# Gated cross-attention and mixture of experts: the feed-forward of tile 30 is computed between the two passes over the tokens

## Chip, core and metric

The kernel runs on one core of one Trainium2 chip. The metric is the device time of one execution in microseconds, lower is better. A time given for the kernel before is the median of three executions unless it is said to be that of the profiled one.

## What is computed

The input x has 2 sequences (b) of 2048 tokens with 512 features. The reference, cut to what matters:

```python
x = x + tanh(g_xattn) * attention(layernorm(x), ctx)        # 16 heads, 128 context tokens
h = layernorm(x)
shared = (silu(h @ shared_gate) * (h @ shared_up)) @ shared_down        # 512 -> 512 -> 512
coef   = top-2 of softmax(h @ router), other experts 0                  # 8 experts
routed = sum over e of coef[:, e] * ((silu(h @ gate[e]) * (h @ up[e])) @ down[e])   # 512 -> 256 -> 512
x = x + tanh(g_ffn) * (routed + shared)
```

## The kernel before

The 4096 tokens are 32 tiles of 128 rows, numbered so that the even tile 2n holds rows of the first sequence and the odd tile 2n+1 the same rows of the second. `HALF` is 16. Every product with weights is made of three float16 matmuls, high by high, high by low and low by high half (`shared_product`, `shared_down` and `split_product` on TensorE), which stand in for one float32 product. There is no scheduler: each engine's instructions are written out by hand, in the order in which they run on it, with semaphores between the engines. `pipeline` writes the first steps of a loop out, then makes a hardware loop (`Fori`) of the middle, and writes out the last steps. `beside` functions put single pieces of work into written-out steps.

**Pass 1** goes over the 32 tiles: attention, second layernorm, router, top-2. It stores x1 (the attention's result, `x1_dram`, shown as x_rows), the normed rows (`xn_dram`, shown as normed_rows) and, for even tiles alone, the transposed normed rows in two halves (`xt_dram`, shown as normed_transposed). It scatters each token's number into per-expert lists in DRAM (`rows_of` on GpSimd, list_dram, shown as token_of_row). For odd tiles the shared feed-forward is computed within pass 1: an up and a gate product of 48 matmuls each (`shared_product`), Tanh on ScalarE (`shared_tanh`), two VectorE operations (`shared_act`), a high half on ScalarE (`shared_high`), a low half on VectorE (`shared_low_half`), a down product of 12 matmuls (`shared_down`), and a VectorE operation that adds x1 (`shared_base`). For that x1 is fetched back from DRAM (`fetch_x1`), and the sum is stored over it (`store_base`). J27, J29 and J31 are the feed-forwards of the odd tiles 27, 29 and 31.

**The gap** lies between the passes. VectorE computes from the counts of tokens per expert where each of 71 slots begins (`plan`); a slot is 128 tokens of one expert. The remaining two of four chunks of the down weights are split (`down_high` on ScalarE, `down_low` on VectorE), and the last odd feed-forwards are finished. All engines meet at the semaphore `pass1_over`, which has to reach 5, one from each. SyncE gives its one only after the stores of pass 1, the scatters (`rows_out`) and the plan have landed, behind a drain; GpSimd gives its own behind a drain too.

**Pass 2** (`body2`) goes over the 71 slots. SyncE fetches 128 token numbers (line 487), GpSimd gathers these rows (line 613), TensorE transposes them (line 1391) and multiplies (lines 1399 to 1401), 18 matmuls of 512 columns a slot, and ScalarE's queue stores the result (`y_dram`, expert_rows). `beside2(it)` puts the remaining pieces of the gap at step `it` of pass 2: here lie the down product of J31 (TensorE, steps 0 and 1), two down chunks (VectorE, steps 0 and 2), two base sums (VectorE, steps 0 and 5), and on SyncE their stores and the fetch of x1 (steps 3 and 7). `rows_to_slots` (VectorE, step 6) turns list rows into rows of expert_rows.

**Pass 3** (`body3`) goes over 16 pairs n, each an even tile and the odd tile behind it. For the even one the shared feed-forward is computed (96 matmuls of 128 columns, lines 1449 to 1451, then 12 of 512 columns, lines 1459 to 1461, with Silu on ScalarE, line 856). For both, VectorE adds two gathered expert rows each (lines 1353 to 1361) and ScalarE's queue stores the output (line 851). A pair needs seven transfers of 256 KB in and two out. Steps 0 to 5 of pass 3 are written out, steps 6 to 15 are the hardware loop, steps 16 to 19 are written out; pair n's products of up and gate are at step n+1, its down product at step n+2, its sums at step n+3.

## Time and profile before

| what | value |
|---|---|
| three executions | 1111.62, 1119.67, 1120.0 us, median 1119.67 |
| the profiled execution, its own time | 1121.49 us |
| its span in the trace | 1119.2 us |
| TensorE busy | 1034.1 us, 92% of the span |
| VectorE, ScalarE, GpSimd busy | 775.9, 502.7, 423.9 us |
| moved by DMA | 147.3 MB, 132 GB/s over the span |
| mean granted TensorE clock | 0.942 |

TensorE is PE in the profile, and its weight loads, which run beside its matmuls, are PEld. Pass 1 reaches to about 601 us, pass 2 runs from 622 us to about 952 us, pass 3 to the end. A profile gives the busy time of each engine, and the idle time before an instruction with what ended it ("<-"). "issue" is a wait for nothing that the profile shows. The granted clock is a share of 2.4 GHz; 0.5 is the lower of its two levels, 1.2 GHz. Since PE's share is 92%, most idle time of other engines costs nothing; what matters is where PE itself idles or works at the lower clock.

### The profile page before, as it was taken

How to read it: one execution, taken by the hardware profiler on the slowest of the kernel's cores; microseconds unless marked ns; L12 is line 12 of the kernel's file. 1: busy time of each engine (PE TensorE's matmuls, PEld its weight loads, DVE VectorE, ACT ScalarE, POOL GpSimd, SP SyncE). 2: the span in 40 equal slices, each digit the busy share in tenths (PEclk: the TensorE clock that was granted, in tenths of full speed). 3: DMA queues.
4: the chain of work that ended last, by engine and by line, in shares of the span. 5: the costliest groups of instructions: out<-in, count | busy, mean ns of one | idle time of the engine just before them, and what ended most of it. 6: DMA issues, size and time to landing. Idle time of an engine off the chain costs nothing.

```text
span 1119.2 us, 31212 instructions
## 1 busy us (share of the span) xinstructions
PE 1034.1 (92%) x10160; PEld 789.9 (71%) x10161; DVE 775.9 (69%) x2795; ACT 502.7 (45%) x1010; POOL 423.9 (38%) x606
## 2 busy tenths in 40 slices
PE   5889999999999999999985799999999999979896
PEld 4788889988899988889883345555555555767773
DVE  5578789877788888888575476666666666254644
ACT  2356545546566666665442344444444444111110
POOL 4333435545455555555323222222222220245442
PEclk9787889999899999999988799999999999989998
DMA  9502745553444443333244333333333352378785
GB/s 373 199 21 88 238 117 84 102 107 87 52 79 101 105 106 103 80 96 98 82 115 114 104 114 116 119 113 118 116 113 113 116 156 76 106 240 287 239 285 188
DMA packets 76754, 147.30 MB, mean 132 GB/s; under 512 B 20912, under 2 KB 23088, under 8 KB 73872
## 3 DMA queue, kind: packets, MB, share of 16 engines
q1 hardware_dynamic: 46800, 68.11, 24.4%
q0 software_dynamic: 12896, 35.58, 10.9%
q10 hardware_dynamic: 16992, 42.74, 9.8%
q8 instruction: 41, 0.67, 0.3%
q14 instruction: 25, 0.20, 0.1%
HBM read 94.04 MB, written 52.35 MB: 131 GB/s over the span
## 4 chain that ended last, share of the span: by engine, by line
PE 75%; DVE 8%; issue 8%; ACT 4%; POOL 2%; DMA 1%; SPq 0%; another core or an unknown queue 0%; ACTq 0%; DVEq 0%; POOLq 0%
PE bank L1391 10%; PE bank L1399 8%; PE bank L1400 8%; PE bank L1401 8%; PE bank L1499 8%; PE bank L1449 5%; PE bank L1475 5%; PE bank L1451 5%; PE bank L1450 5%; PE bank L1459 2%; PE bank L1461 2%; PE bank L1460 2%; PE bank L1516 2%; PE bank L1514 2%; PE bank L1515 2%
## 5 line engine op out<-in xcount | busy, mean ns | idle before, releaser
L1391 PE MATMUL bank<-ident,arena 128*128 128x128 f32 (+1 forms) x1336 | 183.7, 274 | 17.1 <-DMA arena<-normed_rows,arena 14.4
L1451 PE MATMUL bank<-arena,weights 128*128 128x128 f16 x1024 | 187.7, 226 | 8.4 <-issue 8.2
L1449 PE MATMUL bank<-arena,weights 128*128 128x128 f16 x1024 | 188.0, 226 | 5.3 <-issue 5.2
L1450 PE MATMUL bank<-arena,weights 128*128 128x128 f16 x1024 | 187.8, 226 | 5.1 <-issue 5.1
L1391 PEld LDWEIGHTS bank<-ident,arena 128*128 128x128 f32 (+1 forms) x1336 | 147.1, 144 | 38.5 <-issue 16.1
L613 POOL DMA_INDIRECT arena<-normed_rows,arena x71 | 67.1, 945 | 258.7 <-PE bank L1391 206.7
L570 POOL TENSOR_TENSOR arena<-arena 128x512 f32<-128x512 f32 x96 | 100.9, 1051 | 156.0 <-DVE arena L951 152.0
L1499 PE MATMUL bank<-arena 128*128 128x33 f32 x1024 | 140.1, 283 | 8.8 <-ACT arena L656 7.4
L1499 PEld LDWEIGHTS bank<-arena 128*128 128x128 f32 x1024 | 134.6, 204 | 16.3 <-ACT arena L656 11.7
L951 DVE CUSTOM_DVE_ANT_0 arena<-bank,arena 128x128 f32<-128x128 f32 x512 | 117.0, 285 | 34.6 <-PE bank L1475 30.2
L656 ACT ACTIVATE arena<-bank 128x512 f32<-128x512 f32 x128 | 76.1, 595 | 126.1 <-PE bank L1391 120.8
L1449 PEld LDWEIGHTS bank<-arena,weights 128*128 128x128 f16 x1024 | 103.6, 101 | 16.5 <-issue 10.1
L1450 PEld LDWEIGHTS bank<-arena,weights 128*128 128x128 f16 x1024 | 103.8, 101 | 10.5 <-issue 8.1
L1451 PEld LDWEIGHTS bank<-arena,weights 128*128 128x128 f16 x1024 | 104.0, 102 | 8.2 <-issue 8.2
L1399 PE MATMUL bank<-weights,arena 128*128 x284 | 108.4, 382 | 0.6 <-issue 0.3
L1400 PE MATMUL bank<-weights,arena 128*128 x284 | 108.4, 382 | 0.0
L1401 PE MATMUL bank<-weights,arena 128*128 x284 | 108.2, 381 | 0.0
L1325 DVE TENSOR_SCALAR arena<-bank,arena,w_back 128x512 f32<-128x512 f32 x71 | 57.5, 810 | 54.3 <-PE bank L1401 54.3
L1514 PE MATMUL bank<-arena 128*128 128x128 f16 x512 | 93.5, 227 | 1.5 <-DVE arena L1006 1.4
L1515 PE MATMUL bank<-arena 128*128 128x128 f16 x512 | 93.4, 227 | 0.0
L1516 PE MATMUL bank<-arena 128*128 128x128 f16 x512 | 93.2, 226 | 0.0
L1475 PE MATMUL bank<-arena 32*128 32x128 f32 x1024 | 81.1, 301 | 11.4 <-ACT arena L725 9.6
(235 smaller groups left out, 2281.0 us busy)
## 6 DMA issues: line engine op xcount, KB each, us to landing
expert_rows<-arena ACTq DMA_DIRECT2D x71, 256.0 KB, 2.2
arena<-in_x SPq DMA_DIRECT2D x64, 256.0 KB, 5.3
x_rows<-arena SPq DMA_DIRECT2D x48, 256.0 KB
arena<-x_rows SPq DMA_DIRECT2D x48, 256.0 KB
weights<-in_w_gu ACTq DMA_DIRECT2D x8, 1024.0 KB, 7.0
normed_rows<-arena SPq DMA_DIRECT2D x32, 256.0 KB
out<-weights ACTq DMA_DIRECT2D x32, 256.0 KB, 3.1
weights<-in_w_down ACTq DMA_DIRECT2D x4, 1024.0 KB, 13.6
```

The lines of the kernel that those rows point to most:

```text
L951: last = d.tensor_tensor_reduce(score[u][:, hh * T:(hh + 1) * T], bank[2 + k % 2][:, h * T:(h + 1) * T], mask_bias[u], 1.0, LOWEST, ALU.ad ...
L1391: last = t.transpose(dst[:, c * P:(c + 1) * P], src[:, c * P:(c + 1) * P], (ident16 if src.dtype == F16 else ident)[:, :])
L1399: t.matmul(dst, hi[:, rows], w_hi(c), start=(c == 0), stop=False)
L1400: t.matmul(dst, hi[:, rows], w_lo(c), start=False, stop=False)
L1401: last = t.matmul(dst, lo[:, rows], w_hi(c), start=False, stop=(c == chunks - 1))
L1449: t.matmul(at, shared(c, part, 0, dc), x_hi_c, start=(c == 0), stop=False)
L1450: t.matmul(at, shared(c, part, 0, dc), x_lo_c, start=False, stop=False)
L1451: last = t.matmul(at, shared(c, part, 1, dc), x_hi_c, start=False, stop=(c == EC - 1))
L1475: mm = t.matmul(bank[2 + g % 2][:, c * T:(c + 1) * T], q_t[u][rows, c * P:(c + 1) * P], k_t[rows, c, u, :], start=True, stop=True)
L1499: last = t.matmul(bank[A_BANK][:, at:at + D + 1], probs_t[k % 2][:, h * P:(h + 1) * P], vaug[:, u, k * HG + h, :], start=True, stop=True)
L1514: t.matmul(dst, wq[:, 0, at:at + P], x_hi[:, xs], start=(ci == 0), stop=False)
L1515: t.matmul(dst, wq[:, 0, at:at + P], x_lo[:, xs], start=False, stop=False)
```

## The change

The shared feed-forward of tile 30, the even tile of the last pair, is no longer a part of pass 3. It becomes the job `J30` and is computed in the gap, behind J31's products. `PAIRS` is 15, so pass 3 goes over 15 pairs with a feed-forward, and what is left of pair 15 (four gathers, two fetches of x1, four VectorE operations and two stores) is written beside pair 14 (`last_pair`, tiles `e_x1`, `e_y`, `e_out`). The transposed rows of tile 30 are neither stored nor fetched. With `FIRST` at 17 the loop of pass 3 on each engine is now steps 6 to 13, and steps 14 to 18 are written out.

On TensorE the gap is ordered anew. J29's up and gate products come forward to the end of pass 1, ahead of the router of tile 30; the counts are made ahead of the rest of J31's up product; then follow J30's two products and three down products, J29, J31, J30, all ahead of pass 2. On VectorE the base sum of J27 moves behind `plan`, and all of J29, J31 and J30 and the down chunk 2 come ahead of the meeting point, except for J30's base sum. The base sums of J31 and J30 take x1 from the tiles `x1[1]` and `x1[0]` on chip (`last_base`), so that J31's x1 is not fetched. All three stores of base sums stand behind the list fetches of slots 0 to 7 in SyncE's queue. The drains of SyncE and GpSimd ahead of `pass1_over` become plain increments. Tiles of pass 2 change places so that the x1 tiles stay whole.

The core of the diff (the same swap of `HALF` for `PAIRS` in each engine's `body3` is shown once):

```diff
-        FIRST = HALF
+        FIRST = HALF + 1
-        N27, N28, N29, N30, N31 = range(NT - 5, NT)
-        J27, J29, J31 = N27 // 2, N29 // 2, N31 // 2
+        J27, J29, J31, J30 = N27 // 2, N29 // 2, N31 // 2, NT // 2
+        PAIRS = HALF - 1
...
-            sp.wait_ge(x2t_ready, N30 + 1)
-            sp.dma_start(xt_dram[N30 // 2:N30 // 2 + 1].rearrange("a p d -> (a p) d"), x2t[0]).then_inc(x2t_out, 16)
             store_xn(N31)
             store_base(J27)
             fetch_x1(J29)
-            sp.wait_ge(x2t_out, 16 * HALF)
+            sp.wait_ge(x2t_out, 16 * PAIRS)
             for u in range(2):
                 sp.wait_ge(x1_out[u], 16 * HALF)
                 sp.wait_ge(xn2_out[u], 16 * HALF)
                 sp.wait_ge(rows_out[u], 16 * TOP * HALF)
             sp.wait_ge(plan_ready, 1)
-            sp.drain().then_inc(pass1_over, 1)
+            sp.sem_inc(pass1_over, 1)
             sp.wait_ge(pass1_over, 5)
...
+                if isinstance(n, int) and n == PAIRS - 1:
+                    for b in range(B):
+                        sp.dma_start(e_x1[b], x1_dram[PAIRS * P + b * S:PAIRS * P + b * S + P, :]).then_inc(e_x1_here, 16)
 
             def beside2(it):
-                if it == 3:
+                if it == 7:
                     store_base(J29)
-                    fetch_x1(J31)
-                if it == 7:
-                    store_base(J31)
+                    for done, at, rows in ((J31, N31 // 2 * P + S, s_x1), (J30, N30 // 2 * P, s_t)):
+                        sp.wait_ge(s_base_done, done + 1)
+                        sp.dma_start(x1_dram[at:at + P, :], rows).then_inc(s_base_out, 16)
                 if it == SLOTS:
-                    sp.wait_ge(s_base_out, 16 * HALF)
+                    sp.wait_ge(s_base_out, 16 * (HALF + 1))
...
-            g.drain().then_inc(pass1_over, 1)
+            pool.sem_inc(pass1_over, 1)
...
+                if isinstance(n, int) and n == PAIRS - 1:
+                    for b in range(B):
+                        for k in range(TOP):
+                            at = PAIRS * (B * TOP) + b * TOP + k
+                            g.indirect_dma_start(e_y[b][k], None, y_dram,
+                                                 bass.IndirectOffsetOnAxis(ap=row_all[:, at:at + 1], axis=0)).then_inc(e_y_here, 16)
...
             router_exp(N30)
+            shared_tanh(J29)
             router_exp(N31)
             a.drain().then_inc(pass1_over, 1)
             act.wait_ge(av_done, EC * NT)
             down_high(1)
-            shared_tanh(J29)
             down_high(2)
+            shared_tanh(J31)
             shared_high(J29)
-            shared_tanh(J31)
+            shared_high(J31)
+            shared_tanh(J30)
+            shared_high(J30)
             act.wait_ge(pass1_over, 5)
...
             def beside2(it):
                 if it == 0:
-                    shared_high(J31)
-                if it == 1:
                     down_high(3)
...
+            def last_base(j, x_rows, to):
+                dve.wait_ge(fd_done, j + 1)
+                d.scalar_tensor_tensor(to, bank[DOWN_BANK[j]][:, :], f_back[:, :], x_rows, ALU.mult, ALU.add).then_inc(s_base_done, 1)
 
...
@@ -1290,7 +1324,6 @@
             best_two(N30)
             choose(N30)
             rows_listed(N29)
-            shared_base(J27)
             logit_peak(N31)
             ranked(N30)
             best_two(N31)
@@ -1300,10 +1333,18 @@
             rows_listed(N31)
             d.drain().then_inc(pass1_over, 1)
             plan()
+            shared_base(J27)
             shared_act(J29)
+            shared_act(J31)
             shared_low_half(J29)
+            shared_low_half(J31)
             down_low(1)
-            shared_act(J31)
+            shared_act(J30)
+            shared_base(J29)
+            shared_low_half(J30)
+            dve.wait_ge(s_base_done, J29 + 1)
+            last_base(J31, x1[1], s_x1)
+            down_low(2)
             dve.wait_ge(pass1_over, 5)
...
+            def last_pair():
+                at = PAIRS * (B * TOP)
+                dve.wait_ge(e_x1_here, 16 * B)
+                dve.wait_ge(e_y_here, 16 * B * TOP)
+                for b in range(B):
+                    p = prob_all[:, at + b * TOP:at + b * TOP + 1]
+                    d.scalar_tensor_tensor(e_out[b], e_y[b][0], p, e_x1[b], ALU.mult, ALU.add).then_inc(e_c1_done, 1)
+                for b in range(B):
+                    p = prob_all[:, at + b * TOP + 1:at + b * TOP + 2]
+                    dve.wait_ge(e_c1_done, b + 1)
+                    d.scalar_tensor_tensor(e_out[b], e_y[b][1], p, e_out[b], ALU.mult, ALU.add).then_inc(e_out_ready, 1)
+
             def body3(J, v):
                 n, j, u = tile(J, v, 2)
-                if live(n, HALF):
...
-                if live(n, HALF):
+                if isinstance(n, int) and n == PAIRS - 1:
+                    last_pair()
+                if live(n, PAIRS):
...
             def beside2(it):
                 if it == 0:
-                    shared_low_half(J31)
-                    shared_base(J29)
-                    down_low(2)
+                    dve.wait_ge(f_h_lo_done, J30 + 1)
+                    last_base(J30, x1[0], s_t)
+                if it == 1:
+                    down_low(3)
                 if it == 2:
-                    down_low(3)
-                if it == 5:
-                    shared_base(J31, DOWN_BANK[J31])
+                    dve.wait_ge(s_base_done, J30 + 1)
                 if it == 6:
                     rows_to_slots()
             pipeline(dve, body2, SLOTS, LAG2, SPAN2, beside=beside2)
-            pipeline(dve, body3, HALF, LAG3, start=LAG2)
+            pipeline(dve, body3, PAIRS, LAG3, start=LAG2)
...
+            pe.wait_ge(q_ready, NT)
+            pe.wait_ge(x2t_ready, N29 + 1)
+            shared_product(bank[UP_BANK[J29]], x2t[1], 1, (0, 1, 2))
             turn_rows(N30)
-            pe.wait_ge(x2t_ready, N29 + 1)
-            pe.wait_ge(f_h_ready, J29)
-            shared_product(bank[UP_BANK[J29]], x2t[1], 1, range(DS // P))
+            shared_product(bank[UP_BANK[J29]], x2t[1], 1, (3,))
+            pe.wait_ge(f_h_ready, J27 + 1)
+            shared_product(bank[GATE_BANK[J29]], x2t[1], 0, range(DS // P)).then_inc(fu_done, 1)
             pe.wait_ge(r_exp_done, N29 + 1)
             pe.wait_ge(at_row_done, N28 + 1)
             router_logits(N30, x2t[0])
             turn_rows(N31)
-            pe.wait_ge(f_h_lo_done, J27 + 1)
-            shared_down(bank[DOWN_BANK[J27]][:, :], s_h_hi, s_h_lo, (0, 1))
             pe.wait_ge(pt_ready, EC * NT)
             rank(N29)
+            pe.wait_ge(f_h_lo_done, J27 + 1)
+            shared_down(bank[DOWN_BANK[J27]][:, :], *h_of[J27], (0, 1))
             pe.wait_ge(attn_done[1], NT)
             router_logits(N31, x_halves)
-            shared_down(bank[DOWN_BANK[J27]][:, :], s_h_hi, s_h_lo, (2, 3)).then_inc(fd_done, 1)
+            shared_down(bank[DOWN_BANK[J27]][:, :], *h_of[J27], (2, 3)).then_inc(fd_done, 1)
+            rank(N30)
             shared_product(bank[UP_BANK[J31]], x_halves, 1, (0, 1))
-            rank(N30)
-            shared_product(bank[UP_BANK[J31]], x_halves, 1, (2, 3))
-            pe.wait_ge(s_base_done, J29)
-            shared_product(bank[GATE_BANK[J29]], x2t[1], 0, (0, 1))
             rank(N31)
             pe.wait_ge(seen_done, NT)
-            pe.wait_ge(q_ready, NT)
-            t.matmul(bank[0][:, 0:NX], ones[:, :], seen[:, :], start=True, stop=True).then_inc(counts_done, 1)
+            t.matmul(bank[P_BANK][:, 0:NX], ones[:, :], seen[:, :], start=True, stop=True).then_inc(counts_done, 1)
             t.drain().then_inc(pass1_over, 1)
-            shared_product(bank[GATE_BANK[J29]], x2t[1], 0, (2, 3)).then_inc(fu_done, 1)
+            shared_product(bank[UP_BANK[J31]], x_halves, 1, (2, 3))
             shared_product(bank[GATE_BANK[J31]], x_halves, 0, range(DS // P)).then_inc(fu_done, 1)
+            pe.wait_ge(r_exp_done, N31 + 1)
+            shared_product(bank[UP_BANK[J30]], x2t[0], 1, range(DS // P))
+            shared_product(bank[GATE_BANK[J30]], x2t[0], 0, range(DS // P)).then_inc(fu_done, 1)
             pe.wait_ge(f_h_lo_done, J29 + 1)
-            shared_down(bank[DOWN_BANK[J29]][:, :], s_h_hi, s_h_lo, range(DS // P)).then_inc(fd_done, 1)
+            pe.wait_ge(s_base_done, J27 + 1)
+            shared_down(bank[DOWN_BANK[J29]][:, :], *h_of[J29], range(DS // P)).then_inc(fd_done, 1)
+            pe.wait_ge(f_h_lo_done, J31 + 1)
+            pe.wait_ge(at_row_done, NT)
+            pe.wait_ge(plan_ready, 1)
+            shared_down(bank[DOWN_BANK[J31]][:, :], *h_of[J31], range(DS // P)).then_inc(fd_done, 1)
+            pe.wait_ge(f_h_lo_done, J30 + 1)
+            shared_down(bank[DOWN_BANK[J30]][:, :], *h_of[J30], range(DS // P)).then_inc(fd_done, 1)
 
             pe.wait_ge(pass1_over, 5)
...
 
             def beside2(it):
-                if it == 0:
-                    pe.wait_ge(f_h_ready, J31 + 1)
-                if it == 1:
-                    pe.wait_ge(f_h_lo_done, J31 + 1)
-                    pe.wait_ge(at_row_done, NT)
-                    shared_down(bank[DOWN_BANK[J31]][:, :], s_h_hi, s_h_lo, range(DS // P)).then_inc(fd_done, 1)
+                if it == 2:
+                    pe.wait_ge(s_base_done, J30 + 1)
                 if it == SLOTS + 1:
                     pe.wait_ge(g_h_ready, SLOTS)
                 if it == SLOTS + 2:
@@ -1724,7 +1783,7 @@
```

How the change moves instructions, at the two places where the gap meets pass 2. A row is an instruction's line, the operation with what it writes and reads, and the semaphores for which it waits.

VectorE before, from the end of the plan (lines 1185 to 1187) over J29's pieces (bank7 and bank6), down chunk 1 (line 1102) and J31's (bank2 and bank3) into pass 2, whose first row is line 1319:

```order
L1187 CAST slot_expert<-arena 128x71 [waits plan_step]
L1250 SCALAR_TENSOR_TENSOR arena<-arena,bank7 128x512 [waits f_act_ready]
L1252 SCALAR_TENSOR_TENSOR arena<-bank6,arena 128x512 [waits s_t_done]
L1246 SCALAR_TENSOR_TENSOR arena<-arena 128x512 [waits f_h_hi_done]
L1102 SCALAR_TENSOR_TENSOR arena<-arena,w_scale 128x2x1024 [waits prep_hi]
L1250 SCALAR_TENSOR_TENSOR arena<-arena,bank2 128x512 [waits f_act_ready]
L1252 SCALAR_TENSOR_TENSOR arena<-bank3,arena 128x512 [waits s_t_done]
L1319 SCALAR_TENSOR_TENSOR arena<-bank0,arena 128x512 [waits g_hi_ready,pass1_over]
L1246 SCALAR_TENSOR_TENSOR arena<-arena 128x512 [waits f_h_hi_done]
L1080 SCALAR_TENSOR_TENSOR arena<-bank6,f_back,arena 128x512 [waits s_base_out,s_x1_here,fd_done]
L1102 SCALAR_TENSOR_TENSOR arena<-arena,w_scale 128x2x1024 [waits prep_hi]
```

VectorE with the change, the same place (line 1107 is a base sum with x1 from DRAM, 1280 and 1282 are the two operations of `shared_act`, 1275 the low half, 1129 a down chunk, 1286 a base sum with x1 on chip, 1360 the first row of pass 2):

```order
L1280 SCALAR_TENSOR_TENSOR arena<-arena,bank0 128x512 [waits f_act_ready]
L1282 SCALAR_TENSOR_TENSOR arena<-bank7,arena 128x512 [waits s_t_done]
L1280 SCALAR_TENSOR_TENSOR arena<-arena,bank2 128x512 [waits f_act_ready]
L1282 SCALAR_TENSOR_TENSOR arena<-bank3,arena 128x512 [waits s_t_done]
L1275 SCALAR_TENSOR_TENSOR arena<-arena 128x512 [waits f_h_hi_done] x2
L1129 SCALAR_TENSOR_TENSOR arena<-arena,w_scale 128x2x1024 [waits prep_hi]
L1280 SCALAR_TENSOR_TENSOR arena<-arena,bank1 128x512 [waits f_act_ready]
L1282 SCALAR_TENSOR_TENSOR arena<-bank5,arena 128x512 [waits s_t_done]
L1107 SCALAR_TENSOR_TENSOR arena<-bank6,f_back,arena 128x512 [waits s_base_out,s_x1_here,fd_done]
L1286 SCALAR_TENSOR_TENSOR arena<-bank4,f_back,arena 128x512 [waits fd_done,s_base_done]
L1129 SCALAR_TENSOR_TENSOR arena<-arena,w_scale 128x2x1024 [waits prep_hi]
L1360 SCALAR_TENSOR_TENSOR arena<-bank0,arena 128x512 [waits g_hi_ready,pass1_over]
```

The second down chunk, J31's low half and two base sums now stand ahead of the wait for `pass1_over`, and J30's operations (bank1, bank5) have joined them.

SyncE before, behind the list fetches of slots 0 to 3, where a base sum is stored (line 432) and x1 fetched (line 437) ahead of the list fetches of slots 4 to 7:

```order
L487 DMA arena<-token_of_row 128x1
L432 DMA x1_rows<-arena 128x512 [waits s_base_done]
L437 DMA arena<-x1_rows 128x512 [waits s_base_done,x1_out1]
L486 TENSOR_LOAD slot_row [waits xg_here0]
...
L487 DMA arena<-token_of_row 128x1
L432 DMA x1_rows<-arena 128x512 [waits s_base_done]
L323 UNCONDITIONAL_BRANCH
```

SyncE with the change, behind the list fetch of slot 7 (line 499), ahead of the loop:

```order
L499 DMA arena<-token_of_row 128x1
L446 DMA x1_rows<-arena 128x512 [waits s_base_done]
L520 DMA x1_rows<-arena 128x512 [waits s_base_done] x2
L336 UNCONDITIONAL_BRANCH
```

The store and fetch between slots 3 and 4 are gone; three stores stand where one stood.

## Rows read from the trace of the kernel before

**Rows 1.** The page: busy time of TensorE, its share, its instructions.

```profile
PE 1034.1 (92%) x10160; PEld 789.9 (71%) x10161; DVE 775.9 (69%) x2795; ACT 502.7 (45%) x1010; POOL 423.9 (38%) x606
```

**Rows 2.** Stretches of the gap: busy time, instructions, clock, DMA share.

```profile
core 0: us, PE busy (x) PEld busy (x) DVE busy (x) ACT busy (x) POOL busy (x), PEclk, DMA share, GB/s
580.50:601.60 21.10, 18.28 (x243) 15.48 (x243) 16.89 (x83) 7.14 (x11) 9.75 (x14) 0.92 0.80 220
604.00:608.50 4.50, 4.45 (x12) 1.52 (x12) 3.54 (x3) 0.69 (x1) 0.00 (x0) 0.62 0.02 1
608.50:621.90 13.40, 0.00 (x1) 0.01 (x1) 0.00 (x0) 0.00 (x0) 2.89 (x3) 0.60 0.12 24
621.90:628.90 7.00, 6.42 (x20) 3.13 (x21) 4.81 (x5) 3.00 (x4) 0.95 (x1) 0.55 0.56 179
628.90:631.60 2.70, 2.70 (x15) 1.25 (x13) 1.22 (x4) 2.42 (x3) 0.94 (x1) 1.00 0.06 4
```

**Rows 3.** Waits of SyncE's queue, 560 to 660 us (total, times, longest).

```profile
SPq L432 <- DVE arena L1080: 33.5, 3, 20.8
SPq L476 <- DMA token_of_row<-arena: 15.3, 1, 15.3
SPq L486 <- POOLq L606: 2.6, 1, 2.6
```

**Rows 4.** The two drains, by line (duration ns, then start us).

```profile
L479 SPq DRAIN  x1: 7/7/7, 612.0 to 612.0; - x1
...
L606 POOLq DRAIN  x1: 16382/16382/16382, 598.2 to 598.2; - x1
```

**Rows 5.** In order of time around the gap: start, duration, engine, idle before.

```profile
600.05 0.96 POOL L554 DMA_INDIRECT token_of_row<-arena  x1 [0.30 <-issue]
...
615.54 3.57 SPq L487 DMA_DIRECT2D arena<-token_of_row  x4
...
621.92 1.08 PE L1391 MATMUL bank<-ident,arena 128*128 128x128 f32 x4 [13.42 <-DMA arena<-normed_rows,arena]
```

**Rows 6.** VectorE in order of time: behind the plan, slot 0, down chunk 3.

```profile
601.20 0.68 DVE L1250 SCALAR_TENSOR_TENSOR arena<-arena,bank 128x512 f32<-128x512 f32 x1
...
630.86 0.16 DVE L1337 RECIPROCAL arena<-arena 128x1 f32<-128x1 f32 x1
631.98 0.48 DVE L1314 SCALAR_TENSOR_TENSOR arena<-arena 128x256 f16<-128x256 f32 x1 [0.96 <-ACT arena L829]
...
636.55 2.33 DVE L1102 SCALAR_TENSOR_TENSOR arena<-weights,w_scale,arena 128x2048 f16<-128x2048 f32 x1
```

**Rows 7.** TensorE in pass 2, steps 3 and 7, in order of time.

```profile
639.13 0.39 PE L1399 MATMUL bank<-arena 128*128 x1 [1.11 <-DVE arena L1102]
...
659.32 0.39 PE L1391 MATMUL bank<-ident,arena 128*128 128x128 f16 x4 [0.52 <-DVE arena L1314]
660.38 0.65 PE L1391 MATMUL bank<-ident,arena 128*128 128x128 f32 x4 [0.67 <-DMA arena<-normed_rows,arena]
```

**Rows 8.** The chain that ended last, 651 to 661 us.

```profile
651.73 0.76 DVE arena L1080
...
655.21 1.60 DMA arena<-token_of_row
656.81 3.45 DMA arena<-normed_rows,arena
```

**Rows 9.** Stretches of pass 3, columns as in rows 2.

```profile
978.30:989.30 11.00, 4.06 (x31) 2.08 (x30) 4.18 (x6) 1.32 (x2) 7.43 (x10) 0.72 0.84 254
...
997.50:1005.50 8.00, 8.00 (x110) 6.54 (x109) 5.14 (x9) 1.95 (x3) 2.85 (x4) 1.00 0.73 243
1005.50:1093.40 87.90, 82.30 (x1081) 65.66 (x1080) 47.48 (x71) 13.21 (x20) 41.72 (x49) 1.00 0.79 264
1093.40:1104.50 11.10, 7.08 (x98) 5.76 (x96) 3.90 (x6) 0.00 (x0) 7.22 (x8) 0.92 0.91 313
1104.50:1119.20 14.70, 7.83 (x27) 2.96 (x24) 8.15 (x12) 1.32 (x2) 0.00 (x0) 0.73 0.30 113
```

75 lines of the change are left out of this document (49 added, 26 removed).

## The prediction

> **What bounds the kernel now.** I read the page first: TensorE is busy 92% of the span, with 1034.1 us [rows 1]. Then the busy time by stretches, to see where TensorE is idle or slow, and there the waits and the chain that ended last. There are two such places near the change. The first is the gap. TensorE's last matmul ends at 608.5 us and its next begins at 621.9, with nothing on any engine but GpSimd's issues between, and the granted clock falls to 0.60 there, so pass 2 begins near the lower level (0.55) [rows 2]. The second is pass 3, where TensorE is busy 82.3 of 87.9 us in the loop at full clock, so it is TensorE's matmuls, and not the transfers (DMA share 0.79), that set the pace [rows 9].
>
> What keeps the gap open is read from SyncE. Its wait for the landing of the scatters lasts 15.3 us, and then 2.6 us more for GpSimd [rows 3]. SyncE's own drain begins at 612.0 and takes 7 ns; GpSimd's begins at 598.2 and takes 16.382 us, to 614.6 [rows 4]. So the scatters, the last of which GpSimd issued at 600.05 to 601.0, had landed by 612.0, and GpSimd's drain held everybody for 2.6 us more. From 614.6 to TensorE's first transpose at 621.92 there are 7.3 us of slot number, list fetch and gather [rows 5].
>
> **Does the new work fit into the gap?** TensorE's last product ends at about 601.6 today [rows 2]. One shared feed-forward is 108 matmuls, 8.0 us at full clock (stretch 997.5:1005.5 with its 110) [rows 9]. Behind the products the gap gets this, plus J29's down product, which it has already, and J31's, which comes out of pass 2: 12 matmuls in 2.7 us at full clock, in 4.5 at a clock of 0.62 [rows 2]. J29's products, which come forward, fill idle time at the end of pass 1 and only help. So 601.6 + 8.0 + 2 x 2.7 = 615.0 at full clock. At the lower level everything doubles: 601.6 + 26.8 = 628.4. VectorE has, from the end of the plan at 601.2, twelve operations of 512 columns at 0.68 us and two down chunks at 2.33 us: 12.8 us, to 614.0 [rows 6], beside TensorE, with a few waits of under 1 us. The first gathered rows arrive, by the sum below, at 619.3. I take 615 to 618 for the end, since TensorE is continuously busy to 601.6 and should keep its clock; then the whole of J30 costs nothing and the cover is the 7.3 us of fetch and gather and the wait for the scatters. If that cover is gone, each us behind 619.3 costs one.
>
> **The terms.** All are against the profiled execution: 1121.5 us of its own time, 1119.2 of span and 2.3 around it, which stay.
>
> (a) The meeting point. GpSimd now gives its increment without a drain, and SyncE still waits for the landing of the scatters. With that at 612.0 as before, pass 2 starts 614.6 - 612.0 = 2.6 us earlier. The landing itself can move. J27's base sum stands behind the plan now, so the logits of tile 31 don't wait for it and the last scatters are issued 1 to 3 us earlier; but they land as a long queue, 11 us behind the last issue, and moving 1 to 3 us up a queue may bring nothing. J27's store and J29's fetch are issued later, about 601, into that queue; the store of tile 30's transposed rows is gone. The bounds are 1 and 5; I take 2.6.
>
> (b) The ramp of pass 2. J31's 12 matmuls (2.7 us in 628.90:631.60 with three transposes, 2.6 alone) leave TensorE's queue, and its wait of 1.11 us for down chunk 3 at 639.13 goes [rows 2, 7]. What is late next is chunk 3 itself: it moves on VectorE from step 2 to step 1, in front of the low half of slot 0. Slot 0's product ends at 628.9, its reciprocal at 631.0; with 2.33 us of chunk and 0.48 of low half behind that it is 633.8, that is 4.9 us [rows 6]. TensorE has slot 1's 12 matmuls and a few transposes to cover it, 3.0 us, so 1.9 us are exposed. 2.6 + 1.1 - 1.9 = 1.8. Bounds 0 and 3.7.
>
> (c) List fetches. Today the list fetch of slot 8 stands behind a store in SyncE's queue that waits up to 20.8 us for J31's base sum [rows 3]. The chain shows it: base sum at 651.73, then store and list fetch, landing from 655.21, gather from 656.81 for 3.45 us, TensorE at 660.38 [rows 8, 7]. TensorE sits idle for 0.67 us for these rows, and I add 0.3 for the burst of transposes that is split in two there; the 0.52 us before it, where `rows_to_slots` on VectorE delays the transposes of 659.32, stays [rows 7]. With the change all base sums are there when SyncE comes to them and nothing blocks. 1.0 us, bounds 0.7 and 1.5.
>
> (d) Pass 3. Ten pairs take 87.9 us in the loop, 8.8 each [rows 9]. One goes. Its transfers, but for one fetch, stay: four gathers, two fetches, two stores go beside pair 14 and have two pairs' time. What the tail adds: four VectorE operations at 0.68 us, 2.7 us, of which I count 0.6, since TensorE's last down product runs beside them. And the written-out steps. In today's tail the 96 matmuls of pair 15 take 11.1 us (1093.4:1104.5) against some 5.4, a loss of 5.7 us to waits marked "issue", and the down products behind them run at a clock of 0.73 [rows 9]. With the change the written-out steps begin with pair 13. I take this loss once, as today, and 1.0 us for the matmuls of pairs 12 and 14 near it at the lower clock. 8.8 - 0.6 - 1.0 = 7.2. Bounds: 3 with half of such a loss once more and gathers in the way, 13 with no such loss at all.
>
> Sum: 2.6 + 1.8 + 1.0 + 7.2 = 12.6, so 1121.5 - 12.6 = 1108.9. The profiled execution stands 1.8 us above the median of 1119.7, so on that scale I forecast **1107 us** (1107.1), 1.1% faster, with 1102 to 1111 as this case's own range. A measurement of this kernel can tell about 1% (11 us) from no change; its three executions lie 8 us apart. Chance 0.55.
>
> **Rivals.** (1) The written-out tail costs once more: step 14 and step 15 are both outside the loop, and a second loss of 5.7 us falls on pair 14's products. For it: at the head of pass 3, also written out, TensorE issues 30 weight loads in 11.0 us while gathers run back to back and the DMA share is 0.84 [rows 9]. Against it: in the next written-out step, 997.5:1005.5, there is no loss at a share of 0.73. Gain 12.6 - 5.7 = 6.9, so on the median's scale, as for all rivals, 1113 us; 0.14.
>
> (2) The tail costs nothing. The losses there may belong to the eight back-to-back gathers and not to the code, and shift. A written-out pair takes 8.0 us and a looped one 8.8 [rows 9], so one looped pair less of the two beyond the one that vanishes is worth 0.8, and the 5.7 us are not paid: 12.6 + 5.7 + 0.8 = 19.1, so 1101 us; 0.16. This is what the Trainium skill would have: its page "Runtime: NRT & Kernel Launch", section "Instruction fetch mechanics", holds that prefetch is sequential, that a taken branch outside the window stalls the engine, and that kernels are better unrolled. By that rule the move of two steps out of the loop is a gain; the trace speaks on both sides, with 8.0 against 8.8 for it and 11.1 us for 96 written-out matmuls against it.
>
> (3) Pass 3 is bound by transfers. Of the nine transfers of pair 15 only one goes, 256 KB, about 1 us at 264 GB/s. Then (d) is 1 and not 7.2: 12.6 - 6.2 = 6.4, 1113 us. Against it is TensorE's 94% in the loop, with idle time marked "issue" and none for a transfer; 0.10.
>
> (4) Slower than before: the written-out steps starve as the head of pass 3 does. There 30 loads that should take 1.7 us took 11.0, 9.3 lost [rows 9]. The change puts two whole pairs and a down product outside the loop beside eight gathers. If each pair pays 9.3 and again as much for the half clock and the late gathers behind it, 37.2, against 5.7 today, the sum is 12.6 - 31.5 = -18.9, 1139 us; with only 9.3 a pair it is 12.6 - 12.9, no change. It ends slower from 18.3 us (12.6 + 5.7) of stalls on. 0.05, for the whole span from 1121 up.
>
> (5) The gap overruns. At the lower clock throughout, TensorE ends at 628.4 and not before 619.3. That costs 9.1 us of the 12.6: 1116 us. For it: today's down product there already runs at 0.62. Against it: that one came behind 2.4 us of idleness, which J30's products fill. 0.08. That the change doesn't do what it says is not a case: the order shows the work ahead of the meeting point.
>
> **How the numbers follow.** The likeliest case gives 1107. To leave out 0.2 I go to rival 2 at one end with a little more of (a) and (b), 1098, and to rivals 3 and 5 at the other, 1116. Faster by over 1% is below 1108.5: over six tenths of the 0.55, all of rival 2, and a little of the 0.02 that is left over, 0.54. Slower by over 1% is above 1130.9: 0.04, rival 4's upper half and what I don't see. Within 1%: 0.42.
>
> **What would show it.** (a): GpSimd's drain gone, list fetch of slot 0 some 0.9 us behind the landing of the last scatter near 612, TensorE's first transpose of pass 2 at 619 to 620, with no matmul of J30 behind 618. (b): step 4 of pass 2 4 to 5 us earlier than 640.4, a wait for chunk 3 at step 3 and none at the down product. (c): no idle time for gathered rows near step 8. (d): pass 3 shorter by some 7 us, pairs still 8.8 us apart in the loop, one stretch of slow issues within the products of pair 13. Wrong would be: J30's down product in front of the transposes, a landing of the scatters behind 613 because J27's store and J29's fetch got in their way, slow issues through both pairs 13 and 14, or a DVE tail in which `last_pair` waits for its gathers.

## The result, and the profile after

| | kernel before | changed kernel |
|---|---|---|
| median of ten executions | 1112.92 us (1109.84 to 1120.0) | 1100.15 us (1093.67 to 1106.24) |
| ratio | 1 | 0.9863 (95% interval 0.9828 to 0.9899) |
| profiled execution | 1121.49 us, span 1119.2, clock 0.942 | 1104.55 us, span 1102.8, clock 0.949 |

The change makes the kernel faster, by 1.4% in means (1114.7 to 1099.5 us, of which the ratio is made) and by 1.1% in medians (12.8 us). My sum of gains was 12.6 us, my forecast of the time 1107: the range 1098 to 1116 holds 1100, but the forecast stands 7 us above it. The base was too high. I had set 12.6 under the median of three executions, 1119.67; ten of them, those three among them, have 1112.92. Against that base 1107 is a gain of 5.9 us, less than half of the 12.8 measured. All ratios below are of fast executions, those within 1.5% of a kernel's fastest, and this leaves out, among others, seven of e1's twelve (the traced one too, at 1133.6 us; over all twelve e1's median is 1122.65 us against 1127.79, 0.995), five of e4's twelve, two of e12's six and one of e7's that took 1994.8 us.

The two profiled executions differ by 16.9 us, and not all of that is the change. The trace shows it where both kernels still do the same. Two stretches of pass 1, columns as in [rows 2], first of the kernel before:

```profile
100.00:200.00 100.00, 94.42 (x1098) 86.03 (x1098) 85.61 (x380) 55.56 (x120) 47.04 (x72) 0.90 0.54 138
200.00:300.00 100.00, 95.37 (x1128) 86.51 (x1128) 78.67 (x372) 54.02 (x119) 51.87 (x78) 0.90 0.45 84
```

and of the changed one:

```profile
100.00:200.00 100.00, 95.42 (x1149) 87.98 (x1149) 88.21 (x389) 57.72 (x126) 49.04 (x78) 0.91 0.59 146
200.00:300.00 100.00, 96.58 (x1187) 87.99 (x1185) 81.20 (x396) 57.46 (x126) 51.67 (x78) 0.95 0.46 85
```

TensorE gets through 59 matmuls more in the second stretch, at a granted clock of 0.95 against 0.90. So I measure from a landmark at the end of pass 1, the issue of tile 28's first scatter. GpSimd in order of time, kernel before:

```profile
587.33 1.09 POOL L554 DMA_INDIRECT token_of_row<-arena  x1 [3.23 <-DVE arena L1218]
...
595.70 0.98 POOL L554 DMA_INDIRECT token_of_row<-arena  x1 [3.08 <-DVE arena L1218]
...
618.38 0.99 POOL L613 DMA_INDIRECT arena<-normed_rows,arena  x1 [17.38 <-DMA arena<-token_of_row]
```

and changed kernel, down to the first gathers of pass 2:

```profile
582.25 1.09 POOL L569 DMA_INDIRECT token_of_row<-arena  x1 [3.19 <-DVE arena L1246]
...
588.35 0.98 POOL L569 DMA_INDIRECT token_of_row<-arena  x1 [0.81 <-issue]
...
593.28 0.96 POOL L569 DMA_INDIRECT token_of_row<-arena  x1 [0.30 <-issue]
609.17 3.00 POOL L628 DMA_INDIRECT arena<-normed_rows,arena  x1 [14.93 <-DMA arena<-token_of_row]
612.48 0.96 POOL L628 DMA_INDIRECT arena<-normed_rows,arena  x1 [0.30 <-issue]
```

The landmark comes 5.1 us earlier (587.33 - 582.25). In the nineteen traces of this study it lies anywhere from 571.4 to 592.3, for the kernel before and its variants from 581.4 to 588.2, so these 5.1 us are not counted for the change. Whether they are all chance is open: the four traces of the kernel before and its variants have it at 586.1 us in the mean, the fifteen others at 581.2. That distance is there already at the 33rd of the 64 scatters, near 400 us, where both kernels do the same, and does not grow from there. The landmark isn't quite neutral either, as 50 of TensorE's matmuls more lie ahead of it in the changed kernel (6443 against 6393), nearly all of them J29's gate product (48), which was moved there. The rest of the 16.9: 5.7 us from the landmark to pass 2's last gather, 5.6 from there to the end of the span, 0.5 outside the span.

**The gap.** SyncE's waits (560 to 660 us) and its list fetches in the changed kernel, answering to [rows 3, 5]. It now stands 15.4 us before J27's base sum, and after it only 5.2 for the scatters:

```profile
SPq L446 <- DVE arena L1107: 15.4, 1, 15.4
...
SPq L489 <- DMA token_of_row<-arena: 5.2, 1, 5.2
```

```profile
606.34 3.57 SPq L499 DMA_DIRECT2D arena<-token_of_row  x4
```

TensorE in order of time (its last down products, slot 0, steps 4 and 8), and VectorE's last operations in the gap:

```profile
612.51 0.38 PE L1515 MATMUL bank<-weights,arena 128*128 128x512 f16 x1
614.71 0.63 PE L1445 MATMUL bank<-ident,arena 128*128 128x128 f32 x4 [1.82 <-DMA arena<-normed_rows,arena]
...
630.37 0.83 PE L1445 MATMUL bank<-ident,arena 128*128 128x128 f16 x8
...
649.25 0.86 PE L1445 MATMUL bank<-ident,arena 128*128 128x128 f16 x8 [0.51 <-DVE arena L1355]
650.60 0.39 PE L1453 MATMUL bank<-weights,arena 128*128 x1 [0.49 <-issue]
```

```profile
605.58 0.69 DVE L1280 SCALAR_TENSOR_TENSOR arena<-arena,bank 128x512 f32<-128x512 f32 x1 [4.10 <-ACT arena L807]
...
608.96 2.35 DVE L1129 SCALAR_TENSOR_TENSOR arena<-arena,w_scale 128x2048 f16<-128x2048 f32 x1
```

From the landmark the list fetch came at 28.2 us before (615.54 - 587.33) and comes at 24.1 now: 4.1 earlier. TensorE's first transposes gain only 2.1 (34.6 against 32.5), since the first gather takes 3.00 us on GpSimd in place of 0.99 before (the rows at 609.17 and 618.38), while VectorE splits down chunk 2 from 608.96 to 611.31. VectorE had been idle for 4.1 us a little earlier, ahead of 605.58. TensorE ends at 612.9, 1.8 us ahead of the rows it then waits for. Both are of this one execution: in c0_after, the same kernel once more, the first gather, issued ahead of the chunk, takes 1.24 us, and the first transposes come 30.4 us behind the landmark, 4.2 earlier than in the kernel before, with TensorE only 0.6 us ahead of the rows.

**Pass 3.** Stretches, columns as in [rows 2], answering to [rows 9]: the head, pairs 5 to 11, pairs 12 and 13, pair 14's products, the last down products, and what follows:

```profile
968.20:978.20 10.00, 4.11 (x27) 2.17 (x26) 4.18 (x6) 1.32 (x2) 7.01 (x9) 0.62 0.82 256
993.90:1057.80 63.90, 59.57 (x757) 47.08 (x756) 33.45 (x50) 9.22 (x14) 31.16 (x38) 0.97 0.81 270
1057.80:1074.10 16.30, 16.11 (x218) 13.08 (x217) 9.33 (x14) 2.15 (x4) 6.92 (x8) 1.00 0.80 260
1074.10:1079.90 5.80, 5.70 (x98) 5.46 (x97) 4.09 (x6) 0.48 (x1) 1.21 (x2) 1.00 0.65 212
1079.70:1085.60 5.90, 5.52 (x27) 2.16 (x24) 4.28 (x7) 1.32 (x2) 4.32 (x4) 1.00 0.73 195
1085.60:1102.80 17.20, 0.00 (x0) 0.00 (x0) 6.52 (x10) 0.00 (x0) 3.85 (x4) 0.63 0.61 240
```

The last row is the finding: 17.2 us without a matmul. The longest waits from 1075 us on name it, and VectorE in order of time shows what stands behind it:

```profile
DVE weights L1386 <- DMA weights<-expert_rows,row_all: 8.2, 1, 8.2
ACT arena L884 <- PE bank L1505: 5.3, 1, 5.3
POOL weights L639 <- DVE weights L1416: 5.0, 1, 5.0
```

```profile
1085.32 0.75 DVE L1416 SCALAR_TENSOR_TENSOR weights<-weights,prob_all 128x512 f32<-128x512 f32 x1
1094.23 1.42 DVE L1386 SCALAR_TENSOR_TENSOR weights<-weights,prob_all 128x512 f32<-128x512 f32 x2 [8.16 <-DMA weights<-expert_rows,row_all]
1095.56 1.41 DVE L1390 SCALAR_TENSOR_TENSOR weights<-weights,prob_all 128x512 f32<-128x512 f32 x2
1096.88 0.75 DVE L1408 SCALAR_TENSOR_TENSOR weights<-bank,f_back,arena 128x512 f32<-128x512 f32 x1
```

L1386 is `last_pair`. GpSimd must wait 5.0 us for pair 12's combine before it may issue pair 14's four gathers, the last tile's four stand behind those (1085.9 to 1090.6), and their rows land at 1094.2. Pair 14's own combines wait behind `last_pair`. Before, 6.8 us lay between TensorE's end and the end of the span. TensorE itself needs 16.0 us less from pass 2's last gather to its end (186.4 against 170.4), and 10.4 of them are given back here. In another pair of traces (e3 and c0_after, in the table below) these are 5.4 and 5.9.

### The profile page after: what moved, and what is told of

Read it like the earlier page. It is cut to its first block, busy times and chain, and to the rows that moved or that the text cites. A ratio compares the mean times of both kernels' runs of the same rounds, so it can differ in the third digit from the quotient of the medians.

```text
span 1102.8 us, 31136 instructions
## 1 busy us (share of the span) xinstructions
PE 1025.2 (93%) x10160; PEld 785.6 (71%) x10161; DVE 775.8 (70%) x2796; ACT 501.1 (45%) x1010; POOL 427.8 (39%) x605
## 4 chain that ended last, share of the span: by engine, by line
PE 76%; issue 6%; DVE 6%; ACT 4%; POOL 3%; DMA 3%; another core or an unknown queue 1%; SPq 0%; ACTq 0%; POOLq 0%; DVEq 0%
PE bank L1445 11%; PE bank L1553 9%; PE bank L1453 8%; PE bank L1454 8%; PE bank L1455 8%; PE bank L1529 5%; PE bank L1503 5%; PE bank L1505 5%; PE bank L1504 5%; PE bank L1570 2%; PE bank L1568 2%; PE bank L1569 2%; PE bank L1513 2%; PE bank L1514 2%; PE bank L1515 2%
## 5 line engine op out<-in xcount | busy, mean ns | idle before, releaser
L628 POOL DMA_INDIRECT arena<-normed_rows,arena x71 | 69.4, 977 | 252.5 <-PE bank L1445 224.4
L1503 PEld LDWEIGHTS bank<-arena,weights 128*128 128x128 f16 x1024 | 103.7, 101 | 12.9 <-issue 6.3
L1529 PE MATMUL bank<-arena 32*128 32x128 f32 x1024 | 78.3, 293 | 9.4 <-ACT arena L746 7.5
## 6 DMA issues: line engine op xcount, KB each, us to landing
weights<-in_w_down ACTq DMA_DIRECT2D x4, 1024.0 KB, 13.7
```

Of the source, the lines that this page charges most:

```text
L1503: t.matmul(at, shared(c, part, 0, dc), x_hi_c, start=(c == 0), stop=False)
L1529: mm = t.matmul(bank[2 + g % 2][:, c * T:(c + 1) * T], q_t[u][rows, c * P:(c + 1) * P], k_t[rows, c, u, :], start=True, stop=True)
```

## The experiments

The table has, for each trace, the stretches from the landmark to pass 2's last gather, from there to TensorE's end, and from that to the end of the span (us, from the issue times). Ratios are to the kernel before on the same chip, with the 95% interval. e9, e13 and e15 leave work out, so their outputs are not the reference's. The medians of the kernel before were 1127.8, 1122.5, 1123.6, 1114.7 and 1123.9 us in the five groups.

| kernel | to pass 2's last gather | to TensorE's end | to the end | ratio |
|---|---|---|---|---|
| before | 338.6 | 186.4 | 6.8 | 1 |
| changed | 332.9 | 170.4 | 17.2 | 0.9863 (0.9828 to 0.9899) |
| e1_gathers_first | 332.7 | 197.8 | 9.0 | 0.9873 (0.983 to 0.9917) |
| e2_chunk2_early | 333.5 | 177.4 | 17.3 | 0.9864 (0.9811 to 0.9917) |
| e3_before_no_drain | 337.3 | 190.5 | 10.1 | 0.9964 (0.9931 to 0.9997) |
| e4_drains_back | 335.9 | 180.1 | 15.3 | 0.9899 (0.9856 to 0.9942) |
| c0_after | 332.7 | 185.1 | 16.0 | 0.9907 (0.9867 to 0.9947) |
| e7_last_pair_behind | 330.7 | 185.0 | 12.0 | 0.9864 (0.9806 to 0.9922) |
| e8_behind_and_chunk2 | 333.6 | 185.8 | 12.4 | 0.9876 (0.9821 to 0.9931) |
| e9_quarter_j30 | 334.1 | 185.5 | 15.3 | 0.9942 (0.9907 to 0.9977) |
| e11_spread | 332.3 | 164.6 | 15.5 | 0.9753 (0.9714 to 0.9791) |
| e12_spread_behind_chunk2 | 328.9 | 164.3 | 12.4 | 0.9738 (0.9689 to 0.9786) |
| e13_half_gathers | 334.3 | 151.1 | 14.6 | 0.9585 (0.9542 to 0.9629) |
| e5_base27_early | 334.4 | 188.3 | 15.5 | 0.9899 (0.9854 to 0.9943) |
| e14_before_spread | 336.2 | 169.0 | 7.8 | 0.9854 (0.9817 to 0.9891) |
| e15_plain_rows | 332.5 | 155.3 | 15.3 | 0.9695 (0.9658 to 0.9732) |
| e16_spread_two_early | 330.1 | 166.8 | 10.9 | 0.9791 (0.9741 to 0.9841) |
| e17_both_spread_after | 334.3 | 164.8 | 15.6 | 0.9714 (0.9686 to 0.9743) |
| e18_both_spread_before | 338.2 | 171.5 | 8.0 | 0.9778 (0.9736 to 0.9819) |

### The drains

e3 puts plain increments for the two drains of the kernel before, e4 puts the drains back into the changed one:

```diff
-            sp.drain().then_inc(pass1_over, 1)
+            sp.sem_inc(pass1_over, 1)
-            g.drain().then_inc(pass1_over, 1)
+            pool.sem_inc(pass1_over, 1)
```

> The kernel before with only the two drains at the meeting point replaced by plain increments. Theory A (my term a): the list fetch of slot 0 follows the landing of the last scatter by about 0.9 us in place of 3.5, and the landing stays 11.8 us behind the issue of the last scatter: 2.6 us gained, so list fetch 12.9 us behind that issue in place of 15.5. Rival B: the drain itself made the scatters land sooner or later, then the 11.8 us change. Rival C: it frees nothing, since another engine is late. In the whole time 0.2% faster at most.

> The changed kernel with the two drains at the meeting point put back. Theory A: GpSimd's drain ends some 2.7 us behind the landing of the last scatter, as before, so that the list fetch of slot 0 comes 15.5 us behind the last scatter's issue in place of 13.1: 2.4 us slower, about 1102.6 against the changed kernel's 1100.2 on the same scale. Rival B: with the new work in the gap TensorE or VectorE is the last to be ready anyway and the drain costs less than 1 us.

From the last scatter's issue to the list fetch of slot 0: 15.5 us before, 13.2 in e3; 13.1 in the changed kernel, 17.1 in e4. These differences, 2.3 and 4.0, are not the drains' price alone, since the landing itself moves from one execution to the next: the same stretch is 12.4 us in e14 and 14.7 in e18, which have the drains, and 11.5 to 14.7 in the fourteen traces of the changed kernel and its variants without them. The price can be read within a trace. SyncE sees the landing, and then waits for GpSimd's drain: 2.6 us more in the kernel before, in e14 and in e18, and in e4 the drain ends at 614.36, 2.6 us behind the landing at 611.79. So theory A holds for its cost, 2.6 us. That the landing stands as far behind the last issue in both kernels is not shown; SyncE sees it 8.9 us behind that issue in e14, 12.0 in the kernel before, 11.1 in e18 and 13.5 in e4. The whole times can't size 2.6 us, 0.2%, against intervals of 0.3 to 0.4%.

### J27's base sum, and what makes the scatters earlier

e5 moves `shared_base(J27)` back in front of `logit_peak(N31)`.

> The changed kernel with J27's base sum put back to where it was, on VectorE in front of the logits' peak of tile 31, and with it the release of J27's store and J29's fetch. Theory A (my term a): the base sum's wait held the last scatters back by 1 to 3 us, and the landing follows the issue by 12 us, so the first rows come that much later: from the scatters of tile 28 (the last pair ahead of it) to the last scatter's issue 1.8 us more than the 6.9 us of the changed kernel, like the 8.6 of the kernel before. Rival B: the landing doesn't follow the issue, or the base sum's place does nothing: same stretch, same list fetch. In the whole time under 0.2%.

From tile 28's first scatter to the last scatter: 12.7 us before, 11.0 changed, 11.1 in e5 (10.3 to 11.6 in all traces of the changed kernel's family, 12.7 to 12.9 in the four of the kernel before's). Tile 30's first scatter is 8.4 us behind the landmark before, 6.1 in the changed kernel, 6.9 in e5. So the base sum's place is worth 0.8 us there and nothing at the last scatter: rival B. The 1.7 us come from the rest of the new order; `rank(N30)` now stands ahead of J31's up product on TensorE, but that was not tried by itself.

### Chunk 2 and the slow gather

```diff
             down_low(1)
+            down_low(2)
             shared_act(J30)
 ...
             last_base(J31, x1[1], s_x1)
-            down_low(2)
```

> The changed kernel with down chunk 2 on VectorE (2.35 us) moved from the end of the gap to behind chunk 1, where VectorE has been idle for 3 us. Theory A: the first gather of pass 2 took 3.00 us in place of 0.99 because GpSimd's issue lies under this one long VectorE operation (608.96 to 611.31); with it gone the gather takes about 1.0 us and the first transposes come some 2 us earlier relative to the list fetch of slot 0 (from 8.4 us to about 6.4). Rival B: the gather is slow because of transfers still under way from the scatters; then it stays at 3 us. Rival C: TensorE's last down product at the lower clock (it ended at 612.9) takes over as the bound, and only part of the 2 us is seen. In the whole time under 0.2%.

The first gather takes 0.99 us, as in theory A: what held GpSimd for 2.0 us was one VectorE operation of 2.35 us over it. The other traces bear this out. In the five in which chunk 2 is under way when the first gather begins (the changed kernel, e1, e5, e9, e15) the gather takes 3.00, 1.59, 2.05, 3.10 and 2.62 us and ends 0.9 us behind the chunk's end each time; in those in which it isn't, the first gather takes 0.99 to 1.32. So the 2.0 us are paid in some executions of the changed kernel and not in others. Rival C holds as well: in this execution TensorE lost 4.5 us in tile 30's products (pauses at 595.3 to 598.8 and 599.0 to 600.0) and ended at 613.6, right at its first transposes, so nothing was gained there. The Trainium skill, "DMA: Bandwidth & Descriptors", section "SWDGE vs HWDGE vs iDMA", says that GpSimd writes descriptors to SBUF and that VectorE can lock it out of SBUF in one of its modes; 3.00 against 0.99 us agree with it. That chunk 2 runs in that mode no run here shows.

### Is tile 30's feed-forward free?

> The changed kernel with tile 30's up and gate products left out but for a quarter (24 of 96 matmuls, so tile 30's shared feed-forward is not computed); its activations, its down product and all waits stay. Theory A: its products are hidden in the wait for the scatters, so the first transposes of pass 2 come as far behind the last landing as before, and the whole time stays within 2 us of the changed kernel's. Rival B: they cost more than that, as TensorE ended only 1.8 us before the first transposes in the changed kernel's profile, and slow issues in these products (5.5 us lost in the execution with the drains, 4.5 in the one with chunk 2 moved) push it behind the landing in a part of the executions: 2 to 5 us faster without them.

Nearly. The ratio of e9 is 0.9942 against 0.9907 for c0_after on the same chip, not better without three quarters of the products. The first transposes come 31.0 us behind the landmark against 30.4, but 2.1 us of the 31.0 are the slow gather, which c0_after hardly has. From the list fetch of slot 0 to the first transposes it is 8.5 us in e9, 6.4 without these 2.1, and 6.6 in c0_after: 0.2 us for the products. This is theory A. The margin is thin, though. With all of tile 30's products TensorE ends within 0.8 us of the rows in c0_after, e8, e11, e16 and e17, and in e2, e7 and e12 the transposes follow it without idle time, so that it is TensorE they had waited for; the worst, e2, has 9.2 us from the list fetch to the first transposes and so pays 2.8.

### The end: the last tile's gathers

e1 issues them, and the two fetches, one step earlier; e7 moves `last_pair` and its stores behind pair 14's combines; e8 is e7 with chunk 2 early; c0_after is the changed kernel once more, as their measure.

```diff
-                if isinstance(n, int) and n == PAIRS - 1:
+                if isinstance(n, int) and n == PAIRS - 2:
                     for b in range(B):
                         for k in range(TOP):
```

> The changed kernel with the four gathers and the two fetches of the last even tile issued one step earlier, in front of pair 14's instead of behind them; nothing else moves. Theory A: the end of the changed kernel is set by GpSimd's queue. Its last four gathers run 1085.9 to 1090.6, land at 1094.1, and `last_pair` and pair 14's combines on VectorE stand behind them, so the 10 us between TensorE's end at 1085.6 and then go. Expected: VectorE waits under 1 us in `last_pair`, end of the span some 8 us earlier than the changed kernel's (5 to 9). Rival B: the DMA engines are full there and the last landing is the same whatever the order, gain under 2 us. Rival C: gathers without a pause beside pair 14's products bring back the slow issues that the kernel before has in its tail (5.7 us), gain 2 to 4 us, with idle time marked issue in TensorE's last products.

> The changed kernel itself once more, as the measure for the three others of this group. In the profiled executions so far the last scatter of pass 1, ahead of which nothing but its neighbours differ, was issued anywhere from 589.5 to 603.5 us, and pass 3's products took from 124 to 151 us from the first gather of the expert rows to TensorE's end. Theory A: the gain of the change is 1.0 to 1.7% again, the place of the last scatter and the length of pass 3 vary by some us without any edit, and the 17 us between TensorE's end and the end of the span stay. Rival B: the 17 us were an accident of one execution, and are 7 to 10 here.

> The changed kernel with `last_pair` on VectorE, and its stores, moved from in front of pair 14's combines to behind them; the order of the gathers stays. Theory A: pair 14's gathers land some 5 us ahead of the last pair's, so its five operations (3.3 us) run inside the wait and only `last_pair`'s four (2.7 us) stand behind the last landing: from TensorE's end to the end of the span 13.8 us in place of 17.2, that is 3.4 us faster. Rival B: the stores that now come last, or the landing of the last gathers, which TensorE's end doesn't bind, shift by as much: under 1 us.

> The edit above together with down chunk 2 ahead of tile 30's feed-forward on VectorE. Theory A: the two add up, 3.4 us at the end and up to 2.0 us in the gap, 3.5 to 5.4 in all, 0.3 to 0.5% against the changed kernel. Rival B: in the gap TensorE's own end is the next bound (it was in one execution with only chunk 2 moved, where its products lost 4.5 us to slow issues), so only the 3.4 us at the end are seen.

c0_after has 16.0 us behind TensorE's end, so the 17.2 were no accident. e7 has 12.0 and e8 12.4: theory A's 3.4 us, and 4.0 measured. e1 shortens the same stretch to 9.0, but TensorE ends later (197.8 us against 185.1 in c0_after): rival C. Pair 14's products in the changed kernel took 5.8 us for 98 matmuls (above), and here 17.4 us, with twelve gathers issued one behind the other from 1096.2 to 1111.6:

```profile
1099.60:1117.10 17.50, 10.19 (x98) 7.51 (x97) 4.00 (x6) 0.07 (x1) 9.24 (x11) 0.71 0.76 265
```

TensorE's code is the same; only what GpSimd issues beside it is not. That turned the question from the place in the code to the gathers.

### The slow issues

In c0_after the 96 products of up and gate take 16.2 us in pair 3, 14.0 in pair 8 and 13.4 in pair 13, and 5.5 to 6.7 in the others. Pair 8 stands inside the loop, pairs 3 and 13 in written-out steps. For pair 8, GpSimd in order of time, then the stretch:

```profile
1021.72 0.97 POOL L639 DMA_INDIRECT weights<-expert_rows,arena  x1 [7.88 <-DVE weights L1416]
...
1031.34 0.95 POOL L639 DMA_INDIRECT weights<-expert_rows,arena  x1 [0.30 <-issue]
```

```profile
1021.50:1033.00 11.50, 6.61 (x79) 4.74 (x77) 4.11 (x7) 0.63 (x1) 8.03 (x10) 0.87 0.90 318
```

and, by the same columns, pair 13's stretch:

```profile
1072.80:1086.20 13.40, 8.08 (x98) 6.84 (x97) 4.04 (x6) 0.60 (x1) 8.04 (x10) 0.81 0.86 295
```

The transfers by queue in 1021.50:1033.00:

```profile
q0 software_dynamic: 553, 1.83, 43.5%
q1 hardware_dynamic: 720, 1.31, 34.8%
q10 hardware_dynamic: 288, 0.52, 11.8%
```

Eight gathers in 10.6 us, and TensorE is busy for 6.6 of 11.5 us. The edit of e11, and with e7 and e2 of e12:

```diff
                     for b in range(B):
+                        if b == 1:
+                            hold(pool, pool_passed, (fd_done, FIRST + n))
                         for k in range(TOP):
```

e13 fetches only `k = 0`; e15 has `pool.dma_start(f_y[u][b][k], y_dram[at * P:(at + 1) * P, :])` in place of each gather of the looped pairs.

> The changed kernel with one wait more on GpSimd in pass 3: the two gathers of a pair's second batch wait for TensorE's down product of the pair before, so that no more than four gathers can follow each other in the loop. Theory A: TensorE's stretches of slow issues in pass 3 stand where eight or more gathers run back to back (16 to 20 us lost in three pairs of the last executions of the changed kernel, 9 at the head, 8 each near pairs 8 and 12), because its instructions come by the same transfer engines. With bursts of four the two inner stretches go: pass 3 from the first gather of the expert rows to TensorE's end in 124 to 130 us in place of 139, 1% faster than the changed kernel. Rival B: the stretches belong to the place in TensorE's code and not to the gathers: they stay where they are, and the time as well. Rival C: gathers that start later land later, and VectorE's combines wait for them: same or slower.

> The changed kernel with half of pass 3's gathers left out: of a token's two experts only the first one's row is fetched, and used for both (so the output isn't the reference's); the last even tile keeps its four. All engines do the same work otherwise. Theory A: slow issues in TensorE come from gathers back to back, so with two per pair they go but for the head, where they shrink to under half: pass 3 from the first gather to TensorE's end 15 to 22 us shorter than the 139 us measured for the changed kernel. Rival B: slow issues belong to the code, to fetching instructions outside a loop or to a loop of some 430 instructions: then they stay, and pass 3 is shorter by at most 2 us.

> The changed kernel with the gathers of pass 3's fifteen looped pairs replaced by plain transfers of the same size (four of 256 KB a pair, 128 rows of one stretch of the expert rows, so the output isn't the reference's), issued by GpSimd at the same places behind the same waits; the last even tile's four gathers stay. Theory A: TensorE's slow issues come from GpSimd's making of the gathers' descriptors, or from their many small packets: with plain transfers the stretches in pairs 3, 8 and 12 go, and pass 3 is 124 us or less from the first fetch of expert rows to TensorE's end. Rival B: they come from the load on the transfer engines and on memory, which is the same: the stretches stay, some 139 us.

Most of pass 3, first with spread gathers (e11), then with half of them (e13), then with plain transfers (e15):

```profile
984.00:1073.00 89.00, 87.71 (x1180) 71.37 (x1178) 51.09 (x76) 13.86 (x21) 49.21 (x55) 1.00 0.88 287
```

```profile
964.00:1060.00 96.00, 95.83 (x1298) 78.43 (x1297) 60.05 (x89) 17.12 (x26) 28.49 (x39) 1.00 0.75 239
```

```profile
970.00:1060.00 90.00, 87.31 (x1161) 71.47 (x1159) 55.04 (x81) 14.50 (x22) 27.86 (x59) 0.98 0.88 300
```

TensorE is busy for 98.6%, 99.8% and 97.0%, against 93.2% in the changed kernel's 993.90:1057.80. In e13 the pairs are 7.95 us apart without a pause, the head included. In e11 the pause at the head stays (pair 3's products take 13.7 us), as its first ten gathers still follow one on the other, from 959.3 to 972.5; in e13 and e15 pair 3's take 5.5. In e15 GpSimd's queue issues as many transfers of the same size, the transfer engines are as full as with spread gathers (0.88) and move 300 GB/s against 287; the only wait of TensorE's products in it is 2.7 us for a fetch of transposed rows. A part of it as full as the slow stretch of c0_after (DMA share 0.96 and 316 GB/s against 0.90 and 318) has TensorE busy without a gap:

```profile
1011.50:1023.00 11.50, 11.50 (x161) 9.50 (x159) 5.88 (x10) 2.01 (x3) 4.37 (x9) 1.00 0.96 316
```

From pass 2's last gather to TensorE's end: 185.1 us in c0_after, 164.6 in e11, 155.3 in e15, 151.1 in e13. So the slow issues in pass 3 come from indirect gathers issued one behind the other. The load by itself (e15) and the place in the code (e11, e13) are refuted as causes. By which path a gather holds TensorE's issue is not shown: the three queue rows above have no instruction packets (the page has them as q8 and q14), so the path that I gave in e11's expectation, instructions that share the transfer engines, has no support there; and whether it is the making of descriptors or their kind is open. Nor do gathers explain every pause marked "issue": those of e2 in tile 30's products (4.5 us) and of e4 (2.2 and 3.2 us) begin 1.4 us and more behind the last scatter's issue and well ahead of the first gather, with GpSimd issuing nothing.

> All the edits that helped in a trace, together, on the changed kernel: the second batch's gathers behind the down product, `last_pair` behind pair 14's combines, chunk 2 ahead of tile 30's feed-forward. Theory A: 10 us or so from the spread gathers, 3.4 to 4 from the end, up to 2 from the gap: 1.2% or more faster than the changed kernel, 2.3% faster than the kernel before. Rival B: only the 4 us at the end remain, 0.4% against the changed kernel.

> The changed kernel with spread gathers, `last_pair` behind pair 14's combines and chunk 2 early, and of the last even tile's four gathers the two of its first half one step earlier, in GpSimd's idle time in front of pair 14's. Theory A: the last landing comes 2.5 us earlier, so that 10 us and not 12.4 lie between TensorE's end and the end of the span; 0.2% under the kernel with the first three edits (0.974 of the kernel before). Rival B: six gathers in a row beside pair 14's products bring slow issues back, as sixteen in a row did when all four were moved up (some 11 us in pair 14's products): TensorE ends 2 us or more later, no gain.

e12 is the best version: 0.9738, with 328.9, 164.3 and 12.4 us, each the best or nearly so. On its chip e5, the changed kernel but for one operation's place, had 0.9899, so e12 is 1.6% faster than that; theory A's 1.2%. Against e11's 0.9753 the medians can't tell the 3 us at the end, the traces do. e16 takes 1.5 us more off the end, and TensorE ends 2.5 us later, with eight gathers in a row from 1049.3 to 1059.4 beside the last pair's products (TensorE is busy for 7.9 of 12.0 us):

```profile
1049.00:1061.00 12.00, 7.89 (x85) 5.32 (x83) 4.75 (x7) 1.32 (x2) 7.88 (x9) 0.96 0.85 304
```

That is rival B, no gain to be seen (ratios of 0.9791 and 0.9738, with intervals that overlap). (The row of gathers in e1 was twelve long, not sixteen as the expectation has it.)

### What the change is worth with the stalls out

> The kernel before with the one wait of the spread gathers and nothing else (GpSimd's second batch of a pair waits for TensorE's down product of the pair before). Theory A: most of what the spreading gave the changed kernel (from 0.990 to 0.975 of the kernel before, on chips of like speed) was in pass 3's stalls and is there without the change too: 1 to 2% faster than the kernel before, and the move of tile 30 is then worth what lies between this ratio and 0.975, some 0.5 to 1%. Rival B: the stalls of the kernel before were few on this chip, under 0.5%, and the changed kernel had more of them. It tells how much of the measured gain belongs to the moved feed-forward and how much to the stalls' accidents.

> The changed kernel with the spread gathers, on one chip with the next run (the kernel before with the same wait), so that their two ratios can be set against each other: with TensorE's slow issues out of both, what is left is the move of tile 30. Theory A: the stretches up to the end of pass 2 are worth 4 to 6 us, as in all traces; in pass 3 TensorE saves 4 us (122.9 against 118.4 from the first gather to its end in the single traces), but 8 us more stand behind its end: -3 us. Sum 1 to 3 us, 0.1 to 0.3%, so the two ratios lie within 0.5% of each other. Rival B: the ratios of two chips (0.9753 and 0.9854) are the truth, and the move is worth 1.0%, 11 us, also with spread gathers, as my sum of 12.6 has it.

> The kernel before with the spread gathers, beside the run above. Theory A: its ratio to the kernel before is at most 0.3% above that of the changed kernel with the same wait. Rival B: 1.0% above.

e14: the same one wait makes the kernel before 1.5% faster. On one chip the two kernels with it have 0.9714 and 0.9778, so the change is worth 0.65% (0.9714 / 0.9778 = 0.9935), 7 us, between the two theories; the intervals of 0.3 and 0.4% allow 2 to 13 us. The traces give 3.9 us up to pass 2's last gather, 6.7 at TensorE's end, and -7.6 behind it: 3.0 us from the landmark on, as theory A has it. The other 5.5 of the 8.4 us between the two spans lie ahead of the landmark, where the prediction has no term. From the landmark on, the four pairs of traces give 11.3 us (the first), 4.1 (e3, which has no drains, and c0_after), 0.6 (e14 and e11) and these 3.0.

## Why the prediction was right and wrong

**The base** failed, and with it the forecast time. The step was "The profiled execution stands 1.8 us above the median of 1119.7, so on that scale I forecast 1107 us". The median of three stood 6.8 us above that of ten. The three lay 8 us apart, as I wrote, but I used the spread only for what a measurement can tell, not for the base. The chances were off too: as stated, 0.55, 0.14, 0.16, 0.10, 0.05 and 0.08 add up to 1.08, and leave no 0.02 over.

**(a), the meeting point:** 2.6 forecast. The list fetch comes 4.1 us earlier. The drain's 2.6 are there as forecast, and its mechanism with them. The rest is about the 1.7 us by which the scatters are issued earlier; that so much of it arrived is in part luck, as the landing lies 8.9 to 13.5 us behind the last issue in the traces that show it. The cause that I gave for earlier scatters, J27's base sum, is not the cause (e5). What I missed is the gather slowed by down chunk 2, which takes 2.0 of it in this execution: 2.1 at the first transposes, 4.2 in c0_after.

**(b), the ramp:** step 4 comes 5.0 us earlier (53.1 us behind the landmark before, 48.1 now), of which 2.1 is (a), so 2.9 against 1.8, and (a) and (b) together 5.0 against 4.4.

**(c), list fetches:** TensorE's products of step 8 come 5.7 us earlier (74.0 us behind the landmark before, 68.3 now), so 0.7 against 1.0. Their first row before, answering to that of 650.60:

```profile
661.37 0.39 PE L1399 MATMUL bank<-weights,arena 128*128 x1 [0.33 <-issue]
```

The second wait in [rows 7], for gathered rows, is gone, as the row of 649.25 shows with its eight transposes in one. Up to pass 2's last gather the three terms are 5.7 us; forecast 5.4. In the other pairs of traces they are 3.9 (e14 and e11), 3.9 (e18 and e17) and 4.6 (e3 and c0_after, both without drains).

**The gap** held: TensorE ended at 612.9, inside the time at which rows come, and e9 shows the work nearly free. But it is no wide margin: in e2, e7 and e12 TensorE was last.

**(d), pass 3,** failed in both of its parts, whatever the 5.6 against 7.2 look like. "I take this loss once, as today": the loss of 5.7 us was not paid in the profiled execution; pair 14's 98 matmuls took 5.8 us. Nor does it belong to the tail: in e3, the kernel before without drains, pair 15's 96 products take 6.2 us and not 11.3, while pair 7's take 13.5. The loss goes where eight gathers run together, so that c0_after pays some 8 us of it twice, in pairs 8 and 13, beside the head. The pair itself is worth 7.95 us without pauses (e13) and not 8.8. TensorE's end came 16.0 us earlier, more than the 13.7 that rival 2 has for this part (7.2 + 5.7 + 0.8). And "What the tail adds: four VectorE operations at 0.68 us, 2.7 us, of which I count 0.6" left out the wait in front of them: the gathers stood in GpSimd's queue behind pair 14's, which themselves wait for a combine. I had counted them as transfers that "go beside pair 14 and have two pairs' time"; they had none, because of their place in the queue. That cost 10.4 us, 5.9 between e3 and c0_after, and 7.7 and 7.6 in the two pairs of traces with spread gathers (15.5 against 7.8, 15.6 against 8.0). It is the sign of error that the prediction names, "a DVE tail in which `last_pair` waits for its gathers", without a price or a chance. The small miss of the sum is luck: TensorE's gain varies with the stalls between 4.4 us (e11 against e14), 5.4 (c0_after against e3), 6.7 (e17 against e18) and 16.0. Both parts together, (d) gave 5.6 us in the profiled executions and lost 3.3, 0.5 and 0.9 in these three pairs: where 7.2 was forecast, most traces show no gain.

**The rivals.** (2) named the right cause, the eight gathers one behind the other and not the code, but it ended at a tail that costs nothing, and the loss shifts rather than goes. By the rule that it cites, of the Trainium skill's "Runtime: NRT & Kernel Launch", section "Instruction fetch mechanics", written-out code is the cheaper. The runs don't support that as the cause here: c0_after stalls inside the loop and outside it, e1 in written-out code, e13 in neither; the gathers decide. (1) and (4) are refuted with it: no stall belongs to a written-out step as such. (3), a bound by transfers, is refuted for the loop (e15) but true for the last 17 us, by order in a queue and not by load. (5) costs 0 to 2.8 us in single executions.

## What to carry to other kernels

Ask of every transfer that is moved what stands before it in its engine's queue and what that waits for; a transfer with free buffers and two pairs' time was late by 8 us because it stood behind one that had to wait. Where stalls marked "issue" appear, lay them beside the times at which GpSimd issues gathers before blaming the code; here one wait that breaks bursts of eight into fours was worth 1.5% on the kernel before, as much as the whole change. And measure a change from a landmark behind the last stretch that it leaves alone, against a median of more than three, and in more than one pair of traces: a single pair gave 11.3 us for it, three others 0.6 to 4.1.

## What the hardware showed that I had not expected

- Indirect gathers one behind the other, every 1.26 us, slow TensorE's issue, at the head of pass 3 to 30 weight loads in 11.0 us [rows 9]; plain transfers of the same size at 300 GB/s do not.
- One VectorE operation of 2.35 us over a gather makes its 0.99 us on GpSimd 3.00; in five traces such a gather ends 0.9 us behind the operation.
- GpSimd's drain behind scatters ends 2.6 us after SyncE has seen them land, in all four traces with the drains; the landing itself lies 8.9 to 13.5 us behind the last issue there.
- Pass 1 varies by 21 us between executions, with the granted clock (landmark at 571.4 us with a mean clock of 0.96 up to there, at 592.3 with 0.93), which is more than this change is worth.
